# A fused feed-forward, attention, feed-forward kernel on one core: four ring slots, halved quad loads, and the shift rows copied through GpSimd's queue

## The chip, the core and the metric

The kernel runs on one core of a Trainium2 chip. The metric is the device time of one execution in microseconds (us), the median of several runs. Everything happens in one launch: TensorE (PE) does the matrix products, VectorE (DVE), ScalarE (ACT) and GpSimd (POOL) the element-wise work, and SyncE (SP) issues all copies between the chip's memory and the on-chip buffer (SBUF). Products accumulate in eight banks of a second buffer (PSUM, `ps`).

## What is computed

The reference, cut to its frame (x has 2 x 512 rows of 512 columns, 32 heads of 16 columns, a hidden width of 1792):

```
x = x + 0.5 * ffn(layernorm(x))       # nx = rmsnorm(.) * ln_w;  silu(nx Wg) * (nx Wu) Wd
x = x + attention(layernorm(x))       # below
x = x + 0.5 * ffn(layernorm(x))

qkv = clip(x Wqkv, -8, 8);  q, k = layer norms of q and k with weights and biases
scores = q k^T / 4 + slope[h] * (key - query), masked above the diagonal
out = softmax(scores) v Wo
```

All of it is in float32. The kernel splits every float32 operand of the large products into a high part that TensorE takes exactly and a low rest (`_hi`, `_lo`), and makes three products of them.

## The kernel before

Both feed-forwards are long runs of 128x512 products with the weights arriving in pieces of 512 or 256 KB (`load_piece`, three raw slots). Between them lies attention, which the change touches.

**The stacks and the ring.** The normalised q and k, turned so that head columns lie on partitions, are written to a scratch tensor in the chip's memory, `stacks` (`write_staged`), beside ten constant rows for the slopes and positions. Attention works in 16 groups G of four heads, eight for each half of the batch. Two groups make a quad; `load_quad` brings the 2 x 106 rows of 8 KB of a quad (heads e = 0 and e = 1, operands a = 0 and a = 1) into one of three ring slots with eight copies. A slot is loaded again when the second scores of its last group are done.

**Two score passes.** A group needs its row maxima before its probabilities. In step s (`for s in STEPS`, five parts i in each) TensorE makes the first scores of group s, VectorE takes their maxima (`take_max`), and `shift(s)` writes the maxima as a high and a low part into `mcols` (L975, L976). In step s + 1, part 1, TensorE turns them (`turn_shift`, L1277) and ScalarE takes them to `m_t` (`take_shift`, L720). Then four copies of 4 KB carry them into rows 52 and 53 of the ring (`load_shift`, L440), where they act as one more row of the product. In step s + 2, part 0, `mask_second` waits for these four copies (`shift_loaded`), and from there TensorE makes the second scores of the group, ScalarE their exponentials (L712) and TensorE the products with v (L1294).

**Who issues what.** SyncE's program is one list in a fixed order (`attention_loads`): after the writes and the first two quads, for each step the shift copies of group s - 1, and in some steps a quad behind them. In the first steps writes of the second half's `staged` stand there too. All of it goes through SyncE's one queue. ScalarE makes the high parts of four weight pieces at the end of steps 9, 10, 14 and 15 (`split_high`, L634), GpSimd the low parts (`split_low`, L547). GpSimd has nothing else to do in attention until step 16, where it takes the reciprocal roots for the next normalisation (`norm_tile`, L528 and L529); ScalarE scales with them at part 2 of that step (`scale_tile`, L641), between exponentials.

Of the kernel before, what the change touches and what calls it, by code (L numbers as in the profile page):

```python
# [28 lines left out]
P = 128  # L29
# [16 lines left out]
RAW = 3  # L46
# [7 lines left out]
RINGS = 3  # L54
# [4 lines left out]
QUAD_DMAS = 8 * 16  # L59
WRITES = 4 * 16  # L60
# [110 lines left out]
def quad_count(Q):  # L171

    return QUAD_DMAS * (Q // RINGS + 1)

# [11 lines left out]
def build(nc, x_in, w_gu, w_down, w_qkv, w_out, ln_w, qk_norm, con, out):  # L186
    persistent = ExitStack()
    with persistent:
# [58 lines left out]
        ring = [at(offset, f"ring{p}", [P, 2, QT, KC, P], F32R) for p, offset in enumerate((88960, 105344, 147392))]  # L247
# [9 lines left out]
        xt_hi2 = at(163776, "xt_hi2", [P, KC, B * S], F32R)  # L257
        xt_lo2 = at(180160, "xt_lo2", [P, KC, B * S], F32R)
# [4 lines left out]
        act_hi2 = at(88960, "act_hi2", [P, SLOTS, B * S], F32R)  # L263
# [7 lines left out]
        stacks = nc.dram_tensor("stacks", (B, 2, 8, 40, KC * S), F32R, kind="Internal").ap()  # L271
# [127 lines left out]
        def _(sp):  # L399
# [6 lines left out]
            def write_staged(t):  # L406
# [3 lines left out]
                for kind, a, row in ((0, 0, 0), (1, 0, HD), (2, 1, HD), (3, 1, 0)):  # L410
# [3 lines left out]
            def load_quad(Q):  # L414

                b, i, p = Q // 4, Q % 4, phys_of(Q)
                if Q == 0:
                    sp.wait_ge(con_saved, 64)
                elif Q == 2:
                    sp.wait_ge(v_done, TILES)  # L420
                elif Q >= RINGS:
                    sp.wait_ge(b_filled, NU * (2 * (Q - RINGS) + 2))
                for s in range(QT):
                    sp.wait_ge(written[s], WRITES * (b + 1))
                for e in range(2):
                    for a, to, row, n in ((0, 0, 0, HD), (0, HD, 0, SCORED - HD), (1, 0, 0, 2 * HD),
                                          (1, 2 * HD, HD, SHIFTED - 2 * HD)):
                        rows = slice(ROWS * e + to, ROWS * e + to + n)
                        sp.dma_start(ring[p][rows, a].rearrange("p t k n -> p (t k n)").bitcast(F32),
                                     stacks[b, a, 2 * i + e, row:row + n].bitcast(F32)).then_inc(quad_loaded[p], 16)  # L430

            def load_shift(G):

                p = phys_of(quad_of(G))
                sp.wait_ge(m_taken, G + 1)
                for e in range(2):
                    rows = slice(ROWS * e + SCORED, ROWS * e + SHIFTED)
                    for j in range(2):
                        first = HD * e + 8 * j
# [3 lines left out]
            def attention_loads():  # L443

                for t in range(QT):
                    write_staged(t)
# [995 lines left out]
```

## Time and profile before

| | |
|---|---|
| median of 3 runs | 761.49 us (760.24 to 765.45) |
| profiled execution, its own time | 761.64 us |
| its span, first to last instruction | 759.9 us |
| TensorE busy / VectorE / GpSimd / ScalarE | 720.2 / 311.9 / 264.8 / 226.3 us |
| mean granted TensorE clock | 0.987 |

The span is the time between the first and the last instruction of the profiled execution; 1.7 us of its own time lie around it. Busy times of the engines overlap. The granted clock is the share of full speed (2.4 GHz) that TensorE was allowed. Attention's 16 steps lie between 320 and 510 us.

### The profile page before, as it was taken

To read this page: it belongs to the slowest core of one execution; us is meant where nothing else is said; L and a number is where in the kernel's file an instruction comes from. 1 tells how busy PE (TensorE), PEld (TensorE's weight loads), DVE (VectorE), ACT (ScalarE), POOL (GpSimd) and SP (SyncE) were. 2 spreads that over 40 slices of the span, in tenths; PEclk is the share of its full clock that TensorE was granted. 3 is DMA by queue.
4 is the path that set the end of the run, shared out by engine and by line. 5 is a ranking of instruction groups with operands and counts; after the bars stand their busy time and mean duration, and the time that the engine had idled before them with its cause. 6 is when DMAs were issued, how large, how long until landed. Compare 5 with 4: busy or idle time off the path is not lost.

```text
span 759.9 us, 10792 instructions
## 1 busy us (share of the span) xinstructions
PE 720.2 (95%) x4346; PEld 548.1 (72%) x4346; DVE 311.9 (41%) x507; ACT 226.3 (30%) x364; POOL 264.8 (35%) x240
## 2 busy tenths in 40 slices
PE   3999999999999999997989799989999999999998
PEld 1788888888888888764545456548888888888886
DVE  6521211122135576475767866666312111132111
ACT  4412110021201156514655644573321200121200
POOL 4666640056546366500000200132466520166400
PEclk9999999999999999997989999999999999999999
DMA  7122210022212115857444452010132200031011
GB/s 276 57 83 84 65 47 15 1 68 64 76 56 92 49 43 166 154 184 175 84 85 91 88 115 56 3 44 1 49 104 60 81 27 1 1 110 43 1 55 56
DMA packets 19490, 55.24 MB, mean 73 GB/s; under 512 B 2736, under 2 KB 3248, under 8 KB 17712
## 3 DMA queue, kind: packets, MB, share of 16 engines
q1 hardware_dynamic: 19440, 54.54, 25.3%
q8 instruction: 35, 0.57, 0.3%
q14 instruction: 15, 0.12, 0.1%
HBM read 43.79 MB, written 11.80 MB: 73 GB/s over the span
## 4 chain that ended last, share of the span: by engine, by line
PE 83%; DMA 5%; DVE 3%; ACT 3%; SPq 3%; issue 2%; POOL 1%; ACTq 0%; DVEq 0%
PE ps L1055 23%; PE ps L1057 23%; PE ps L1056 23%; DMA ring<-m_t 4%; PE ps L1294 3%; PE ps L1244 2%; PE ps L1220 2%; ACT probs L712 2%; SPq L440 2%; PE ps L1230 1%; PE ps L1331 1%; SPq L411 1%; DMA x<-x_in 1%; PE ps L1332 1%; PE ps L1338 1%
## 5 line engine op out<-in xcount | busy, mean ns | idle before, releaser
L1055 PE MATMUL ps<-xt_hi,gu_hi 128*128 128x512 f32 x448 | 176.5, 394 | 0.3 <-issue 0.2
L1057 PE MATMUL ps<-xt_lo,gu_hi 128*128 128x512 f32 x448 | 175.1, 391 | 0.0
L1056 PE MATMUL ps<-xt_hi,gu_lo 128*128 128x512 f32 x448 | 174.2, 389 | 0.0
L563 POOL TENSOR_TENSOR act_lo<-act_f,act_hi 128x512 fp32r<-128x512 f32 x56 | 72.8, 1300 | 178.6 <-ACT act_hi L660 178.4
L885 DVE TENSOR_TENSOR act_f<-ps,silu_g 128x512 f32<-128x512 f32 x56 | 38.7, 691 | 225.2 <-PE ps L1057 134.7
L650 ACT ACTIVATE silu_g<-ps 128x512 f32<-128x512 f32 x56 | 33.6, 600 | 300.5 <-PE ps L1057 300.5
L547 POOL TENSOR_TENSOR gu_lo<-raw,gu_hi 128x1024 fp32r<-128x1024 f32 x28 | 69.6, 2484 | 96.6 <-ACT gu_hi L634 58.5
L712 ACT ACTIVATE probs<-ps 128x1024 f32<-128x1024 f32 x80 | 80.3, 1024 | 68.0 <-PE ps L1230 68.0
L1057 PEld LDWEIGHTS ps<-xt_lo,gu_hi 128*128 128x128 f32 x448 | 84.1, 188 | 18.6
L1055 PEld LDWEIGHTS ps<-xt_hi,gu_hi 128*128 128x128 f32 x448 | 84.2, 188 | 18.4 <-issue 1.6
L1056 PEld LDWEIGHTS ps<-xt_hi,gu_lo 128*128 128x128 f32 x448 | 84.1, 188 | 17.7
L962 DVE TENSOR_REDUCE row_max<-ps 128x2 f32<-128x768 f32 (+1 forms) x96 | 79.4, 865 | 37.4 <-PE ps L1244 37.4
L1056 PE MATMUL ps<-wd_hi,act_lo 128*128 128x512 f32 x224 | 88.1, 393 | 0.0
L1055 PE MATMUL ps<-wd_hi,act_hi 128*128 128x512 f32 x224 | 88.1, 393 | 0.0
L1057 PE MATMUL ps<-wd_lo,act_hi 128*128 128x512 f32 x224 | 87.3, 390 | 0.0
L874 DVE SCALAR_TENSOR_TENSOR x<-ps,x 128x512 f32<-128x512 f32 x40 | 27.6, 691 | 125.7 <-PE ps L1057 117.7
L1055 PEld LDWEIGHTS ps<-wd_hi,act_hi 128*128 128x128 f32 x224 | 42.1, 188 | 9.5
L1057 PEld LDWEIGHTS ps<-wd_lo,act_hi 128*128 128x128 f32 x224 | 42.1, 188 | 9.2
L1056 PEld LDWEIGHTS ps<-wd_hi,act_lo 128*128 128x128 f32 x224 | 42.1, 188 | 8.9
L1294 PE MATMUL ps<-probs,vext 128*17 128x256 f32 (+3 forms) x512 | 46.8, 463 | 1.6 <-ACT probs L712 1.6
L1220 PE MATMUL ps<-ring 52*128 52x512 f32 (+3 forms) x256 | 37.6, 353 | 6.3 <-ACT probs L712 4.5
L547 POOL TENSOR_TENSOR wo_lo<-raw,wo_hi 128x1024 fp32r<-128x1024 f32 x2 | 4.7, 2360 | 109.7 <-ACT wo_hi L634 109.7
(104 smaller groups left out, 898.5 us busy)
## 6 DMA issues: line engine op xcount, KB each, us to landing
raw<-w_gu SPq DMA_DIRECT2D x28, 512.0 KB, 3.2
stacks<-staged SPq DMA_DIRECT2D x32, 256.0 KB
raw<-w_down SPq DMA_DIRECT2D x28, 256.0 KB, 2.6
ring<-stacks SPq DMA_DIRECT2D x16, 288.0 KB
ring<-stacks SPq DMA_DIRECT2D x16, 256.0 KB
raw<-w_qkv SPq DMA_DIRECT2D x6, 512.0 KB, 3.2
ring<-stacks SPq DMA_DIRECT2D x16, 176.0 KB
x<-x_in SPq DMA_DIRECT2D x8, 256.0 KB, 7.6
```

What stands on the lines that cost most here:

```text
L547: nc.gpsimd.tensor_tensor(lo, v, hi.bitcast(F32), ALU.subtract).then_inc(piece_lo, 1)
L563: nc.gpsimd.tensor_tensor(act_los[f][:, slot_of(c), at], act_fs[f][:, n % 2, :], act_his[f][:, slot_of(c), at].bitcast(F32), ALU.subtract) ...
L650: nc.scalar.activation(silu_gs[f][:, n % 2, :], ps[:, 2 * (n % 2), :], ACT.Silu).then_inc(silu_done, 1)
L712: nc.scalar.activation(probs[:, idx % PROBS, 0:2 * w].rearrange("p (e n) -> p e n", e=2), ps[:, bank:bank + 2, 0:w], ACT.Exp).then_inc(exp ...
L874: nc.vector.scalar_tensor_tensor(out=x[:, t, :], in0=ps[:, bank, :], scalar=scale, in1=x[:, t, :], op0=ALU.mult, op1=ALU.add).then_inc(x_u ...
L885: nc.vector.tensor_tensor(act_fs[f][:, n % 2, :], ps[:, 2 * (n % 2) + 1, :], silu_gs[f][:, n % 2, :], ALU.mult).then_inc(act_f_ready, 1)
L962: last = nc.vector.tensor_reduce(row_max[:, G % 2, :, j, qt], ps[:, bank:bank + 2, col:col + w], mybir.AxisListType.X, ALU.max)
L1055: nc.tensor.matmul(dst, w[0], v[0], start=first, stop=False)
L1056: nc.tensor.matmul(dst, w[1], v[0], start=False, stop=False)
L1057: return nc.tensor.matmul(dst, w[0], v[1], start=False, stop=last)
L1220: nc.tensor.matmul(ps[:, bank + e, col:col + w].rearrange("p (t n) -> p t n", n=P), ring[p][rows, 0, qt, block_of(G, j), :], ring[p][rows, ...
L1294: last = nc.tensor.matmul(ps[32 * s:32 * s + VW, PV, kc * P:S], vext[:, b, kc, head_of(G, e, j), :], probs[:, (NU * G + i) % PROBS, e * wi ...
```

## The change

- The ring has four slots instead of three, at other addresses; the buffers of the second feed-forward that lay there move.
- The ten constant rows of a slot no longer go through `stacks`: they are kept once in `con_rows` and loaded once into each slot (`load_constant`). A quad is then 2 x 96 rows, in copies of 16, 32, 32 and 16 rows.
- A quad is loaded in two halves (e = 0, e = 1), one in each of two consecutive steps; quads 3 to 7 begin one step earlier than before. The remaining writes of `staged` are spread over steps 1 to 3.
- `load_shift` moves from SyncE's program to GpSimd's. SyncE only waits for `m_taken` in its place.
- The high parts of the four weight pieces move from ScalarE to GpSimd (`split_both`), behind `load_shift` of the same step.
- In step 16, `load_shift(15)` stands ahead of the three `norm_tile` in GpSimd's program.
- The high part of the maxima (L975) is taken with `tensor_tensor` max of m and m instead of a copy.
- ScalarE's program names `take_output` ahead of `take_shift`; as they stand in different parts of a step their order stays.

```diff
@@ -51,12 +51,13 @@
...
-RINGS = 3
+RINGS = 4
...
+FIRST_DMAS = 12 * 16
...
@@ -244,7 +245,7 @@
...
-        ring = [at(offset, f"ring{p}", [P, 2, QT, KC, P], F32R) for p, offset in enumerate((88960, 105344, 147392))]
+        ring = [at(offset, f"ring{p}", [P, 2, QT, KC, P], F32R) for p, offset in enumerate((88960, 105344, 163776, 180160))]
...
@@ -268,7 +269,8 @@
...
-        stacks = nc.dram_tensor("stacks", (B, 2, 8, 40, KC * S), F32R, kind="Internal").ap()
+        con_rows = nc.dram_tensor("con_rows", (8, CON_ROWS, KC * S), F32R, kind="Internal").ap()
+        stacks = nc.dram_tensor("stacks", (B, 2, 8, 2 * HD, KC * S), F32R, kind="Internal").ap()
...
@@ -403,60 +405,66 @@
...
-            def write_staged(t):
+            def write_staged(t, parts=range(4)):
                 b, s = t // QT, t % QT
                 sp.wait_ge(z_staged, 2 * (t + 1))
-                for kind, a, row in ((0, 0, 0), (1, 0, HD), (2, 1, HD), (3, 1, 0)):
+                for kind in parts:
+                    a, row = ((0, 0), (0, HD), (1, HD), (1, 0))[kind]
                     sp.dma_start(stacks[b, a, :, row:row + HD, 512 * s:512 * s + 512].bitcast(F32),
                                  staged[:, s, kind].rearrange("p k n -> p (k n)").bitcast(F32)).then_inc(written[s], 16)
-            def load_quad(Q):
+            def load_constant(p, e):
+                for a, n in ((0, 4), (1, CON_ROWS - 4)):
+                    rows = slice(ROWS * e + 3 * HD, ROWS * e + 3 * HD + n)
+                    sp.dma_start(ring[p][rows, a].rearrange("p t k n -> p (t k n)").bitcast(F32),
+                                 con_rows[2 * p + e, 4 * a:4 * a + n].bitcast(F32)).then_inc(quad_loaded[p], 16)
+            def load_quad(Q, e):
                 b, i, p = Q // 4, Q % 4, phys_of(Q)
-                if Q == 0:
-                    sp.wait_ge(con_saved, 64)
-                elif Q == 2:
-                    sp.wait_ge(v_done, TILES)
+                if Q in (2, 3):
+                    sp.wait_ge(qk_done, 2 * TILES)
                 elif Q >= RINGS:
                     sp.wait_ge(b_filled, NU * (2 * (Q - RINGS) + 2))
                 for s in range(QT):
                     sp.wait_ge(written[s], WRITES * (b + 1))
-                for e in range(2):
-                    for a, to, row, n in ((0, 0, 0, HD), (0, HD, 0, SCORED - HD), (1, 0, 0, 2 * HD),
-                                          (1, 2 * HD, HD, SHIFTED - 2 * HD)):
-                        rows = slice(ROWS * e + to, ROWS * e + to + n)
-                        sp.dma_start(ring[p][rows, a].rearrange("p t k n -> p (t k n)").bitcast(F32),
-                                     stacks[b, a, 2 * i + e, row:row + n].bitcast(F32)).then_inc(quad_loaded[p], 16)
-            def load_shift(G):
-                p = phys_of(quad_of(G))
-                sp.wait_ge(m_taken, G + 1)
-                for e in range(2):
-                    rows = slice(ROWS * e + SCORED, ROWS * e + SHIFTED)
-                    for j in range(2):
-                        first = HD * e + 8 * j
-                        sp.dma_start(ring[p][rows, 0, :, block_of(G, j), :].bitcast(F32),
-                                     m_t[first:first + 8, G % 2, :].bitcast(F32)).then_inc(shift_loaded[G % 2], 16)
+                for a, to, row, n in ((0, 0, 0, HD), (0, HD, 0, 2 * HD), (1, 0, 0, 2 * HD), (1, 2 * HD, HD, HD)):
+                    rows = slice(ROWS * e + to, ROWS * e + to + n)
+                    sp.dma_start(ring[p][rows, a].rearrange("p t k n -> p (t k n)").bitcast(F32),
+                                 stacks[b, a, 2 * i + e, row:row + n].bitcast(F32)).then_inc(quad_loaded[p], 16)
             def attention_loads():
+                sp.wait_ge(x_updated, FFN_UPDATES)
+                sp.wait_ge(con_saved, 16)
+                for p in range(2):
+                    load_constant(p, 0)
+                    load_constant(p, 1)
                 for t in range(QT):
                     write_staged(t)
-                load_quad(0)
-                load_quad(1)
+                for Q in range(2):
+                    for e in range(2):
+                        load_quad(Q, e)
                 write_staged(QT)
                 write_staged(QT + 1)
+                load_quad(2, 0)
+                load_constant(2, 0)
+                load_constant(2, 1)
                 for s in range(1, NG + 1):
-                    load_shift(s - 1)
+                    sp.wait_ge(m_taken, s)
                     if s == 1:
-                        write_staged(QT + 2)
-                        write_staged(QT + 3)
-                    if s == 2:
-                        load_quad(2)
-                    if s >= 4 and s % 2 == 0 and s // 2 + 1 < QUADS:
-                        load_quad(s // 2 + 1)
+                        load_quad(2, 1)
+                        write_staged(QT + 2, (0, 1))
+                    elif s == 2:
+                        write_staged(QT + 2, (2, 3))
+                        write_staged(QT + 3, (0, 1))
+                    elif s == 3:
+                        write_staged(QT + 3, (2, 3))
+                        load_constant(3, 0)
+                        load_constant(3, 1)
+                    if s >= 3 and (s + 3) // 2 < QUADS:
+                        load_quad((s + 3) // 2, (s + 1) % 2)
...
@@ -468,10 +476,7 @@
...
-            for b in range(B):
-                for a, (first, n) in enumerate(((0, 4), (4, CON_ROWS - 4))):
-                    sp.dma_start(stacks[b, a, :, 2 * HD:2 * HD + n].bitcast(F32),
-                                 con[:, first:first + n]).then_inc(con_saved, 16)
+            sp.dma_start(con_rows.bitcast(F32), con).then_inc(con_saved, 16)
...
@@ -546,6 +551,14 @@
...
+            def split_both(p):
+                n = piece_no[p]
+                v, hi, _ = piece_views(p)
+                pool.wait_ge(raw_loaded[n % RAW], 16 * (n // RAW + 1))
+                nc.gpsimd.tensor_copy(hi, v).then_inc(piece_hi, 1)
+                split_low(p)
...
@@ -602,15 +615,32 @@
...
+            def load_shift(G):
+                p = phys_of(quad_of(G))
+                pool.wait_ge(m_taken, G + 1)
+                for e in range(2):
+                    rows = slice(ROWS * e + SCORED, ROWS * e + SHIFTED)
+                    for j in range(2):
+                        first = HD * e + 8 * j
+                        nc.gpsimd.dma_start(ring[p][rows, 0, :, block_of(G, j), :].bitcast(F32),
+                                     m_t[first:first + 8, G % 2, :].bitcast(F32)).then_inc(shift_loaded[G % 2], 16)
             for s in STEPS:
-                for i in range(NU):
-                    if (s, i) == (NG, 3):
-                        for t in range(3):
-                            norm_tile(2, t)
+                if 1 <= s <= NG:
+                    load_shift(s - 1)
+                if s == NG:
+                    for t in range(3):
+                        norm_tile(2, t)
                 if s in WO_AT:
-                    split_low(WO_PIECES[WO_AT[s]])
+                    if WO_AT[s] == 0:
+                        for n in range(QT):
+                            pool.wait_ge(written[n], WRITES * B)
+                    split_both(WO_PIECES[WO_AT[s]])
                 if s in GU_AT:
-                    split_low(("gu", 1, GU_AT[s]))
+                    if GU_AT[s] == 0:
+                        pool.wait_ge(v_done, TILES)
+                    split_both(("gu", 1, GU_AT[s]))
...
@@ -754,12 +784,6 @@
...
-                if s in WO_AT:
-                    for n in range(QT):
-                        act.wait_ge(written[n], WRITES * B)
-                    split_high(WO_PIECES[WO_AT[s]])
-                if s in GU_AT:
-                    split_high(("gu", 1, GU_AT[s]))
...
@@ -972,7 +996,7 @@
...
                 dve.wait_ge(max_taken, NU * (G + 1))
-                link(nc.vector.tensor_copy(split[:, :, :, 0, :], m))
+                link(nc.vector.tensor_tensor(split[:, :, :, 0, :], m, m, ALU.max))
                 nc.vector.tensor_tensor(split[:, :, :, 1, :], m, split[:, :, :, 0, :].bitcast(F32),
                                         ALU.subtract).then_inc(m_ready, 1)
...
```

Left out: the new addresses of the second feed-forward's buffers (`xt_hi2` and `xt_lo2` on slots 0 and 1, `act_hi2` on slots 2 and 3).

## Rows read from the trace of the kernel before

**Rows 1.** The page's busy times of each engine, share of the span and count.
```profile
PE 720.2 (95%) x4346; PEld 548.1 (72%) x4346; DVE 311.9 (41%) x507; ACT 226.3 (30%) x364; POOL 264.8 (35%) x240
```

**Rows 2.** The waits: engine, line, releaser, us in total, times, longest.
```profile
PE ps L1244 <- DMA ring<-m_t: 10.8, 6, 3.8
```

**Rows 3.** Stretches between turned maxima (L1277): length, busy times, granted clock, DMA share, GB/s.
```profile
342.35:425.32 82.97, 72.08 (x873) 39.27 (x869) 57.58 (x87) 45.30 (x58) 2.34 (x1) 0.90 0.50 105
355.88:366.21 10.33, 10.08 (x113) 5.57 (x110) 6.75 (x11) 5.35 (x8) 0.00 (x0) 0.78 0.33 67
405.83:414.39 8.56, 8.26 (x113) 4.63 (x110) 6.75 (x11) 5.44 (x8) 0.00 (x0) 1.00 0.50 91
414.39:425.32 10.93, 8.38 (x114) 4.63 (x110) 8.82 (x12) 6.46 (x9) 2.34 (x1) 1.00 0.47 95
434.64:446.74 12.10, 10.23 (x114) 5.61 (x114) 8.77 (x13) 5.50 (x9) 0.00 (x0) 0.86 0.75 152
```

**Rows 4.** The chain that ended last: start, us, what.
```profile
399.83 3.73 DMA ring<-m_t
...
417.33 5.75 DMA ring<-m_t
```

**Rows 5.** The timeline of an undisturbed step (start, us, engine, line).
```profile
406.55 0.25 ACT L720 ACTIVATE m_t<-ps 32x128 fp32r<-32x128 f32 x1
...
406.82 2.56 SPq L440 DMA_DIRECT2D ring<-m_t  x4
...
412.19 0.11 PEld L1244 LDWEIGHTS ps<-before_half,ident_half 64*128 64x128 bf16 x4 [0.21 <-issue]
```

**Rows 6.** The timeline at the shift of group 0, and TensorE's wait for group 10.
```profile
334.13 2.67 SPq L440 DMA_DIRECT2D ring<-m_t  x4
...
338.11 0.60 PE L1063 MATMUL ps<-ident_bf 128*128 128x512 bf16 x2
...
340.16 0.26 PE L1244 MATMUL ps<-before_half,ident_half 64*128 64x64 bf16 x4 [1.45 <-DMA ring<-m_t]
...
444.54 0.26 PE L1244 MATMUL ps<-before_half,ident_half 64*128 64x64 bf16 x4 [0.82 <-DMA ring<-m_t]
```

**Rows 7.** The timeline where weight pieces are split, steps 9, 10, 14 and 15.
```profile
421.03 2.34 POOL L547 TENSOR_TENSOR wo_lo<-raw,wo_hi 128x1024 fp32r<-128x1024 f32 x1 [101.07 <-ACT wo_hi L634]
421.68 1.72 DVE L975 CAST mcols<-row_max 128x16 fp32r<-128x16 f32 x1
...
434.64 0.33 PE L1277 MATMUL ps<-ident_r,mcols 128*128 128x128 f32 x1 [0.70 <-DVE mcols L976]
...
483.10 0.51 PE L1220 MATMUL ps<-ring 52*128 52x512 f32 x2 [0.69 <-ACT probs L712]
...
495.54 0.33 PE L1277 MATMUL ps<-ident_r,mcols 128*128 128x128 f32 x1 [1.36 <-DVE mcols L976]
```

**Rows 8.** The timeline at the start: GpSimd and VectorE with operands in SBUF.
```profile
19.58 2.39 POOL L547 TENSOR_TENSOR gu_lo<-raw,gu_hi 128x1024 fp32r<-128x1024 f32 x1 [2.32 <-ACT gu_hi L634]
...
19.95 2.56 DVE L823 SCALAR_TENSOR_TENSOR y<-x,mean_var,lnw_row 128x512 f32<-128x512 f32 x1
```

**Rows 9.** The timeline of step 16, the start of the last normalisation.
```profile
495.90 0.27 ACT L720 ACTIVATE m_t<-ps 32x128 fp32r<-32x128 f32 x1 [0.29 <-PE ps L1277]
...
496.39 0.75 POOL L528 TENSOR_SCALAR rstd<-mean_var 128x1 f32<-128x1 f32 x1 [1.15 <-DVE mean_var L806]
...
497.23 0.55 POOL L529 TENSOR_TENSOR rstd<-rstd,power 128x1 f32<-128x1 f32 x1
...
498.15 0.72 ACT L641 ACTIVATE y<-y,rstd 128x512 f32<-128x512 f32 x1 [0.71 <-POOL rstd L529]
```

**Rows 10.** Prices of single instructions (ns min/median/max), and of a store to landing (us).
```profile
L440 SPq DMA_DIRECT2D ring<-m_t x64: 597/612/1044, 334.1 to 498.1; - x64
...
L634 ACT ACTIVATE gu_hi<-raw x4: 1045/1054/1057, 8.6 to 491.7; 128x1024 fp32r<-128x1024 f32 x4
...
out<-x SPq DMA_DIRECT2D x8, 256.0 KB, 2.0
```

More of the change, by code:

```diff
@@ L171, in quad_count @@
 def quad_count(Q):
-    return QUAD_DMAS * (Q // RINGS + 1)
+    return FIRST_DMAS + QUAD_DMAS * (Q // RINGS)
 def block_of(G, j):
@@ L255, in build @@
         probs = at(212928, "probs", [P, PROBS, 1024], F32)
-        xt_hi2 = at(163776, "xt_hi2", [P, KC, B * S], F32R)
-        xt_lo2 = at(180160, "xt_lo2", [P, KC, B * S], F32R)
+        xt_hi2 = at(88960, "xt_hi2", [P, KC, B * S], F32R)
+        xt_lo2 = at(105344, "xt_lo2", [P, KC, B * S], F32R)
         gu_hi2 = at(147392, "gu_hi2", [P, 2, 2, KC, P], F32R)
@@ L262, in build @@
         act_f2 = at(125824, "act_f2", [P, 2, 512], F32)
-        act_hi2 = at(88960, "act_hi2", [P, SLOTS, B * S], F32R)
+        act_hi2 = at(163776, "act_hi2", [P, SLOTS, B * S], F32R)
         act_lo2 = at(196544, "act_lo2", [P, SLOTS, B * S], F32R)
@@ L743, in _ @@
                         exp(s - 2, i)
+                    if i == 0 and s >= 3:
+                        take_output(s - 3)
                     if i == 1 and 1 <= s <= NG:
                         take_shift(s - 1)
-                    if i == 0 and s >= 3:
-                        take_output(s - 3)
                     if i == NU - 1 and 0 <= s - FIRST_OUT < QT:
```

## The prediction

> **What bounds the kernel now.** I read the page's busy times first: TensorE is busy 720.2 of 759.9 us [rows 1], so a change that leaves its work alone can win only some of the 40 us in which it stands still, and what a slow clock adds to its busy time. In attention the list of waits shows one releaser that this change touches: `mask_second` (L1244) waits six times for the shift copies, 10.8 us together [rows 2].
>
> The stretches from one turned maximum to the next show what that is worth. The undisturbed step takes 8.56 us at full clock [rows 3]. The eight steps from 342.35 to 425.32 take 82.97 us, 14.5 more than eight times that. Of the six waits 1.45 us belong to group 0 and 0.82 to group 10 [rows 6], so 8.5 us of these 14.5 are waiting. The other 6.0 are work at the lower of TensorE's two levels, 1.2 GHz: the mean granted clock of the eight steps is 0.90, and one that has hardly a wait in it, at 0.78, takes 10.33 us [rows 3].
>
> Why are the copies late? In the undisturbed step SyncE issues the four in 2.56 us, and TensorE, at 412.19, does not wait for them [rows 5]. On the chain that ended last the fourth copy lands 3.73 to 5.75 us after its issue began [rows 4], in steps in which a quad's eight copies stand ahead of it in SyncE's queue. So the budget can be read: `m_t` is ready at 406.80 and the copies are due at 412.19, 5.4 us later [rows 5]. For group 0 it is 334.13 to 338.71, 4.6 us [rows 6]. From group 10 on it is longer: from the turned maxima at 434.64 [rows 3] to 443.72, where TensorE's wait begins [rows 6], are 9.1 us, against 6.4 in the undisturbed step (405.83 to 412.19).
>
> **What is removed.** The shift copies leave the queue in which the quads stand, a quad shrinks from 212 to 192 rows of 8 KB and comes in halves, one a step. I remove all that the late copies cost: 14.5 (eight steps) + 1.45 (group 0) + 0.8 (group 10) = 16.8 us.
>
> **What the copies cost on GpSimd.** No copy of this trace is issued there. Below, I bound one issue by the cheapest on SyncE, 0.60 us, above by the dearest of the same copy, 1.04 [rows 10]. I take 1.04: GpSimd takes 2.34 us for a subtraction of a weight piece [rows 7] whose copy takes ScalarE 1.05 [rows 10], so its own way through work is the slower one. From the end of the last issue to the landing, a store lands 2.0 us after its issue [rows 10], some 1.4 after an issue of 0.6 ends; with a quad in flight in the same queue it was 3.73 - 0.6 = 3.1 [rows 4]. In a queue of its own the copy is nearer the first; I take 1.7, since the half quad starts at the same `m_taken` and moves beside it. Then the copies land 0.05 + 4 x 1.04 + 1.7 = 5.9 us after `m_t`, 0.5 over the budget.
>
> So the wait does not vanish, it becomes small and regular: groups 1 to 9 wait 0.5 each, 4.5 us; group 0 waits 5.9 - 4.6 = 1.3; later groups not at all. A step at the lower clock costs 1.8 us (10.33 - 8.56); not every wait brings one, since the step from 414.39, 2.4 us longer than 8.56, ran at 1.00 [rows 3]. For nine waits of 0.5 us I put one, rounded to 2.0. Put back: 4.5 + 1.3 + 2.0 = 7.8 us.
>
> **The splits that move to GpSimd.** ScalarE loses four instructions of 1.05 us [rows 10]. One of them stands ahead of an exponential for which TensorE waits 0.69 us [rows 7]; the others lie beside waits for something else. GpSimd takes over the high part, 1.05 us (ScalarE's price) to 2.34 (the subtraction's), in front of the low part, both behind the four copies: it is done 4.2 + 1.05 + 2.34 = 7.6 to 8.9 us after `m_t`. VectorE's write of the maxima meets GpSimd's subtraction: at 421.68 L975 took 1.72 us for 16 columns, until GpSimd's 421.03 + 2.34 was over, and for two more such meetings TensorE waited 0.70 and 1.36 us [rows 7]. In step 9 the write comes 7.3 us after the step's start (414.39 [rows 3] to 421.68), `m_t` 1.0 after it (405.83 to 406.80), so GpSimd is busy until 8.6 to 9.9: it still meets. The one at 421.68, which so far lay beside a wait for copies, now shows, 0.8, and the 0.70 of step 10 stays. Step 15 is longer, 12.4 us from 483.10 to 495.54 [rows 7], so 2.5 us more than 8.56 and the wait in it; its write comes some 9.8 after the start, where GpSimd is about done, and I take 1.1 of the 1.36 as won. Sum: 0.7 + 1.1 - 0.8 = 1.0 us won.
>
> Does the maximum in place of the copy at L975 avoid that meeting? The start of the kernel has a VectorE instruction with two operands in SBUF, L823: begun 0.37 us behind a GpSimd subtraction it took 2.56 us and ended 0.54 after that [rows 8]. The Trainium skill says the same (SBUF — State Buffer, section Who interferes with whom): a VectorE instruction with two SBUF inputs contends with a GpSimd instruction that reads SBUF. By that rule the new form waits as the old one did; were it free of it, 0.8 + 0.7 would be won on top and the sum below would be 754.1.
>
> **What moves in step 16.** `load_shift(15)` now stands ahead of three `norm_tile` on GpSimd. So far the first root was done at 497.78, 1.6 us after `m_t` (496.17), and ScalarE scaled with it 0.37 later, having waited 0.71 [rows 9]. Now it comes after four issues: 4.2 + 1.3 (its two instructions [rows 9]) + 0.1 = 5.6 us after `m_t`, 4.0 later. ScalarE takes its instructions in order, with the exponentials of groups 14 and 15 behind the scaling, and TensorE has little else then: all 4.0 us are on the path. At SyncE's price of an issue it would be 2.3.
>
> **At nothing:** the constants (eight copies into slots 0 and 1 ahead of `write_staged(0)`, on a queue that idles for staged tiles there), the new order of SyncE's list (a quad is due a full step after its second half), the fourth slot itself, the moved buffers. If the second half came late instead, `first_scores` would wait for it, where it never did; the half has over 8 us.
>
> **The sum.** 761.64 us (the profiled execution: span 759.9 and 1.7 around; 0.02% from the median) - 16.8 - 1.0 + 7.8 + 4.0 = 755.6; I say **755.5 us**, 0.8% below the median. Under 1%, 7.6 us, a measurement of this kernel (760.24 to 765.45) tells little from no change.
>
> **Rivals.** *A: the copies fit.* If GpSimd issues at SyncE's price (0.61) they land 0.05 + 2.4 + 1.7 = 4.2 us after `m_t`, within every budget: nothing is put back but 2.3 us in step 16, and the time is 761.64 - 16.8 - 1.0 + 2.3 = 746. For it: they are the same 4 KB copies; against: GpSimd's own instructions are slow for their size.
>
> *B: slower than before, a copy that lands late in every step.* Before, only the steps in which a quad was in flight waited; now a half quad is in flight in every step, and starts with the copies. If they share the engines so that the last lands as on the chain, 3.73 to 5.75 us after its issue began [rows 4], the total is 0.05 + 3 x 1.04 + 3.73 = 6.9 us, or 8.9: groups 1 to 9 wait 1.5 to 3.5 each (13.5 to 31.5), group 0 2.3 to 4.3, and two to five steps fall to the lower clock (4 to 9). That gives 761.64 - 17.8 + 4.0 + 19.8 = 768, up to 793; I put it at 773. It decides from a total of 6.4 us: there nine waits of 1.0, group 0's 1.8 and 3 for the clock eat up the 13.8 that are left of the gain after step 16. A slow issue does the same: 1.3 us each gives 7.0. The Trainium skill speaks for B (DMA: Bandwidth & Descriptors, section Issuing engines are not separate DMA queues): copies issued by different engines run on the same 16 DMA engines and interleave. The undisturbed step [rows 5] had no quad in flight and cannot contradict it.
>
> **Chances and range.** Forecast (750 to 763) 0.44; A (744 to 749) 0.26; B (764 and above) 0.30. Faster by over 1% (below 753.9) is A and a quarter of the forecast, 0.37; slower by over 1% (above 769.1) is most of B, 0.25; the rest 0.38. The range is 745 to 777: it leaves out the lowest part of A and B's upper third. The likeliest case alone has 750 to 763.
>
> **What the profile after would show.** Four issues on GpSimd's queue right behind each `m_t`, of about 1 us; TensorE's waits at L1244 for `ring<-m_t` as many small ones (some ten, 0.5 us) instead of six of up to 3.8; steps 1 to 8 at 9.0 to 9.1 us, mostly at clock 1.00; L975 long only in steps 9 and 10; in step 16 ScalarE's L641 waiting some 4 us for GpSimd's root. The forecast is wrong if the issue on GpSimd is below 0.85 us (A) or over 1.2 (B), if the landing behind it takes more than 2.5 us, or if steps 1 to 8 find another bound above 8.56, VectorE's maxima first.

## The result, and the profile after

The changed kernel takes **779.29 us** (776.61 to 783.61, 4 runs) beside 761.70 for the kernel before: a ratio of 1.0204, interval [1.0163, 1.0245]. It is slower, by 1.6 to 2.5%; the forecast was 755.5, with a range that ended at 777. Rival B happened, with a second loss beside it that was put at nothing. The profiled execution took 776.61 us, 14.97 more than that of before.

Four stretches of the two traces hold the 14.97; a step is counted from one turned maximum to the next. The first turned maximum comes 2.7 us earlier (330.79 after, 333.48 before). From the first to the last turned maximum attention takes 171.83 us in place of 162.06, +9.8. From there to the first product of the second feed-forward it is 17.86 in place of 14.98, +2.9. From that product to the start of the last, the feed-forward takes 4.9 more.

The busy times of the page after, to be read beside [rows 1]:

```profile
PE 728.9 (94%) x4346; PEld 550.7 (71%) x4346; DVE 309.8 (40%) x507; ACT 222.3 (29%) x360; POOL 303.4 (39%) x308
```

TensorE is busy 8.7 us longer with the same 4346 instructions, and stands still 6.2 us longer (span less busy time): both halves of the loss are in this line. GpSimd's 68 new entries are the 64 copies and four high parts.

The waits after, which answer to [rows 2] (L1268 is `mask_second`); the second line is from the waits of step 16 alone (502.62 to 521), where L671 is ScalarE's scaling:

```profile
PE ps L1268 <- DMA ring<-m_t: 21.2, 9, 6.7
...
ACT y L671 <- POOL rstd L534: 2.9, 1, 2.9
```

The copies were to be waited for less; it is 21.2 us in nine waits in place of 10.8 in six. One is group 0's (6.7), the other eight share 14.5.

Next the eleven steps 0 to 10, in which quads are loaded (length; busy times of PE, PEld, DVE, ACT, POOL; granted clock, DMA share, GB/s; as [rows 3]). The row of before is new here, as every kernel below is read against it:

```profile
333.48:446.75 113.27, 97.75 (x1154) 54.16 (x1154) 81.61 (x121) 61.12 (x77) 4.72 (x2) 0.91 0.52 115
```

```profile
330.79:455.85 125.06, 101.29 (x1154) 56.19 (x1154) 79.26 (x121) 59.26 (x75) 30.96 (x48) 0.88 0.46 103
```

Eleven undisturbed steps would be 94.2, 90.9 of them busy and 3.3 idle [rows 3]. The excess is 19.1 before and 30.9 after. Of the 30.9, 20.5 are idle time of TensorE (23.8, length less PE, in place of 3.3) and 10.4 busy time of the same products, at a mean granted clock of 0.88.

One late group shows how it comes about. The timeline after, step 7, answers to [rows 5]:

```profile
412.95 0.25 ACT L750 ACTIVATE m_t<-ps 32x128 fp32r<-32x128 f32 x1
...
413.23 10.26 SPq L435 DMA_DIRECT2D ring<-stacks  x5
...
413.49 2.17 POOL L626 DMA_DIRECT2D ring<-m_t  x4 [8.17 <-ACT m_t L750]
...
420.00 0.26 PE L1268 MATMUL ps<-before_half,ident_half 64*128 64x64 bf16 x4 [1.32 <-DMA ring<-m_t]
```

`m_t` is ready at 413.20. SyncE begins the half quad 0.03 us later, GpSimd the copies 0.29 later. The four issues take 2.17 us and end at 415.66, but the copies land at 420.00, 6.8 us after `m_t` and 4.3 after the last issue. TensorE is done with its other work at 418.68, 5.5 us after `m_t`, and waits 1.32.

For GpSimd's copies the trace holds the time from the start of each one's issue to its landing, the signal that it is done: first from 340 to 440, where a half quad is beside them, then from 462 to 496 (groups 12 to 14), where none is:

```profile
DMA to landing us min/median/max: 3.0/5.2/6.2
...
DMA to landing us min/median/max: 1.6/1.7/1.7
```

The second feed-forward is seen best in its gate products, in count, ns (min/median/max) and first and last start. Before:

```profile
L1055 PE MATMUL ps<-xt_hi,gu_hi x224: 387/389/504, 510.5 to 717.0; 128*128 128x512 f32 x112
```

After:

```profile
L1079 PE MATMUL ps<-xt_hi,gu_hi x224: 393/398/496, 520.5 to 731.5; 128*128 128x512 f32 x112
```

The same products from first to last take 211.0 us in place of 206.5, with the granted clock at 1.00 in both.

### The profile page after: what moved, and what is told of

It is laid out like the page before. It is cut to its first block, busy times and chain, and to the rows that moved or that the text cites. A ratio compares the mean times of both kernels' runs of the same rounds, so it can differ in the third digit from the quotient of the medians.

```text
span 774.8 us, 10835 instructions
## 1 busy us (share of the span) xinstructions
PE 728.9 (94%) x4346; PEld 550.7 (71%) x4346; DVE 309.8 (40%) x507; ACT 222.3 (29%) x360; POOL 303.4 (39%) x308
## 4 chain that ended last, share of the span: by engine, by line
PE 81%; DMA 8%; POOL 3%; ACT 3%; DVE 2%; issue 2%; SPq 0%; ACTq 0%; DVEq 0%
PE ps L1079 23%; PE ps L1081 23%; PE ps L1080 22%; DMA ring<-m_t 7%; PE ps L1318 3%; POOL ring L626 2%; PE ps L1268 2%; ACT probs L742 2%; PE ps L1244 1%; PE ps L1254 1%; PE ps L1355 1%; PE ps L1356 1%; PE ps L1362 1%; DVE row_max L986 1%; PE ps L1168 1%
## 5 line engine op out<-in xcount | busy, mean ns | idle before, releaser
L1080 PEld LDWEIGHTS ps<-xt_hi,gu_lo 128*128 128x128 f32 x448 | 84.2, 188 | 19.1
L626 POOL DMA_DIRECT2D ring<-m_t x64 | 35.0, 551 | 138.7 <-ACT m_t L750 138.7
L1268 PE MATMUL ps<-before_half,ident_half 64*128 64x128 bf16 (+2 forms) x320 | 25.8, 242 | 21.3 <-DMA ring<-m_t 21.2
```

What stands on the lines that cost most here:

```text
L626: nc.gpsimd.dma_start(ring[p][rows, 0, :, block_of(G, j), :].bitcast(F32), m_t[first:first + 8, G % 2, :].bitcast(F32)).then_inc(shift_loa ...
L1080: nc.tensor.matmul(dst, w[1], v[0], start=False, stop=False)
L1268: last = nc.tensor.matmul(blocks[:, :, at[h]:at[h] + width[h]], ident_half[rows, ROWS - ROWS * h:ROWS - ROWS * h + P], part.unsqueeze(1).b ...
```

## The experiments

Theory 1 says that a shift copy is late when bulk traffic starts ahead of it or with it, so that the order of starts decides. Its first rival, theory 2, holds GpSimd's queue slow in itself. A separate theory P puts the feed-forward's loss down to the new addresses. The kernel before took 763.4 to 765.0 in these comparisons. "Steps" are the eleven steps 0 to 10 of the profiled execution, "waits" those of TensorE for `ring<-m_t` (us, and times).

| run | us | ratio to before | steps | waits |
|---|---|---|---|---|
| changed kernel | 779.29 | 1.0204 [1.0163, 1.0245] | 125.06 | 21.2 (9) |
| 1 copies on SyncE | 762.41 | 0.9974 [0.9955, 0.9993] | 111.65 | 13.4 (2) |
| 2 half quads after landing | 763.34 | 0.9983 [0.9963, 1.0002] | 110.51 | 11.0 (2) |
| 3 before, copies on GpSimd | 790.54 | 1.0319 [1.0261, 1.0378] | 138.64 | 25.7 (7) |
| 4 roots first | 779.04 (one run) | | 126.35 | 23.5 (10) |
| 5 as 1, old places | 758.93 | 0.9924 [0.9895, 0.9953] | 105.74 | 7.8 (2) |
| 6 before, new places | 768.66 | 1.0050 [1.0031, 1.0069] | 113.01 | 8.5 (5) |
| 7 spread | 764.50 | 1.0013 [0.9990, 1.0036] | 111.84 | none |
| 8 spread, on GpSimd | 776.14 | 1.0146 [1.0105, 1.0188] | 121.60 | 15.2 (8) |
| 9 pair | **745.75** | 0.9751 [0.9726, 0.9776] | 99.34 | 3.6 (1) |
| 10 pair, on GpSimd | 769.10 | 1.0063 [1.0039, 1.0087] | 125.00 | 15.1 (7) |
| 11 pair, quads after issue | 747.65 | 0.9776 [0.9745, 0.9807] | 98.89 | 3.5 (3) |
| 12 pair, on ScalarE | 763.07 | 0.9986 [0.9963, 1.0008] | 114.27 | 9.7 (8) |

### 1 and 2: the copies back on SyncE, or the half quad held back

Run 1 is the changed kernel with the four copies on SyncE again, ahead of the half quad:

```diff
                 for s in range(1, NG + 1):
-                    sp.wait_ge(m_taken, s)
+                    load_shift(s - 1)
...
             for s in STEPS:
-                if 1 <= s <= NG:
-                    load_shift(s - 1)
```

> The changed kernel with one thing undone: the shift copies go back to SyncE's queue, ahead of each half quad. Theory 1 (the copies on GpSimd's queue are late because a half quad, issued at the same moment, is in front of them on the shared DMA engines): here they are in front of it, land within 3.7 to 4.5 us of m_t, TensorE's waits for ring<-m_t fall from 21 us to under 3, the steps from group 1 to 9 take 8.6 to 8.9 us, and the time is 743 to 750. Theory 2 (GpSimd's queue is slow in itself) expects the same here. Rival (halved quads in every step are the trouble, whoever issues the copies): waits of 1 us and more in most steps, 760 or above. If the second feed-forward still takes 250.7 us (first gate product to last down product) instead of 245.8, the moved buffers are to blame for that; if it is back at 245.8, not.

Run 2 leaves the copies on GpSimd and lets SyncE begin a half quad only when they have landed:

```diff
-                    sp.wait_ge(m_taken, s)
+                    sp.wait_ge(shift_loaded[(s - 1) % 2], 64 * ((s - 1) // 2 + 1))
```

> The changed kernel with the copies on GpSimd's queue, but SyncE waits until they have landed before it issues the half quad and the writes of that step. Theory 1: the copies land 3.6 us after m_t in every step, as they did for groups 12 to 14, which had no quad beside them; TensorE's waits for ring<-m_t fall under 3 us and the time is 746 to 754. Theory 2 (GpSimd's queue slow in itself): they still land 7 us after m_t and the time stays above 772.

Both win back 16 to 17 us, and both miss what theory 1 put there, 743 to 750 and 746 to 754. Run 1's time is in its rival's range, but not by the rival's waits in most steps. GpSimd's queue is not slow in itself: in run 2 its copies are late for two groups only. These two, 0 and 3, are late in run 1 as well. The timeline of run 1 around them:

```profile
329.71 1.36 SPq L421 DMA_DIRECT2D ring<-con_rows  x4
331.26 2.71 SPq L445 DMA_DIRECT2D ring<-m_t  x4
...
344.18 0.34 PE L1266 MATMUL ps<-before_half,ident_half 64*128 64x64 bf16 x4 [8.36 <-DMA ring<-m_t]
...
376.21 0.34 PE L1266 MATMUL ps<-before_half,ident_half 64*128 64x64 bf16 x4 [5.01 <-DMA ring<-m_t]
```

Ahead of group 0's copies stand half of quad 2 and the constants of its slot, and ahead of group 3's a write of `staged`, constants and half of quad 3. This is the new order of SyncE's list, which the prediction put at nothing. The other steps of run 1 are 8.55 to 8.58 us long (9.13, 10.26 and 9.14 at their edges): no bound above 8.56 hides there.

### 3: the copies alone

Run 3 moves `load_shift` to GpSimd in the kernel before, and changes nothing else (the edit is the reverse of run 1's).

> The kernel before with one part of the change alone: the shift copies on GpSimd's queue; three slots and whole quads as they were. Theory 1: SyncE now issues a whole quad (1.7 MB) at the moment of m_t in every second step, so in those steps the copies land 7 us and more after m_t, in the steps between at about 3.6 to 5 us; waits for ring<-m_t of 12 to 22 us in all, and a time of 760 to 775. Theory 2: late in every step, also in those without a quad, 775 or above.

It costs 26 us by itself, more than in the changed kernel and more than theory 1's 760 to 775: here the eight copies of a whole quad start beside it, and the steps that have one take 13.7 to 15.9 us. The time is in theory 2's range, yet its mark, copies late in steps without a quad too, is not there: in the step of 382 us, which has none, the copies land 1.6 to 1.7 us after their issue, in that of 366 us, which has one, 5.2 to 9.1.

### 4: step 16

```diff
-                if 1 <= s <= NG:
-                    load_shift(s - 1)
                 if s == NG:
                     for t in range(3):
                         norm_tile(2, t)
+                if 1 <= s <= NG:
+                    load_shift(s - 1)
```

> The changed kernel with the three norm_tile of step 16 ahead of load_shift(15) on GpSimd. If the copies ahead of them cost the end of attention 2.9 us (17.9 us from the last turned maxima to the first gate product, against 15.0 before), this stretch falls to 15 to 16 us, with nothing else changed; if the copies themselves are what TensorE waits for there, it stays at 17 or more.

The stretch from the last turned maximum to the feed-forward stays: 17.7 us (17.9 in the changed kernel). The wait moved. TensorE's longest waits in that stretch of run 4:

```profile
PE ps L1268 <- DMA ring<-m_t: 1.9, 1, 1.9
PE ps L1318 <- ACT probs L742: 1.5, 2, 0.8
```

In the changed kernel ScalarE waits 2.9 us there for the root; with the roots first, the copies are issued behind them and TensorE waits 1.9 for those. On one engine, one of the two has to come second. With the copies on SyncE the stretch is 15.6 (runs 1, 5, 7 and 9).

### 5 and 6: the addresses

Run 5 is run 1 with the second feed-forward's `xt_hi2`, `xt_lo2` and `act_hi2` at their addresses of before and the ring's slots fitted around them. Run 6 is the kernel before with these buffers at the new ones, and with one wait more, as quad 0's slot now lies where the projections' operands lie:

```diff
-        ring = [at(offset, f"ring{p}", [P, 2, QT, KC, P], F32R) for p, offset in enumerate((88960, 105344, 147392))]
+        ring = [at(offset, f"ring{p}", [P, 2, QT, KC, P], F32R) for p, offset in enumerate((163776, 180160, 147392))]
...
-        xt_hi2 = at(163776, "xt_hi2", [P, KC, B * S], F32R)
-        xt_lo2 = at(180160, "xt_lo2", [P, KC, B * S], F32R)
+        xt_hi2 = at(88960, "xt_hi2", [P, KC, B * S], F32R)
+        xt_lo2 = at(105344, "xt_lo2", [P, KC, B * S], F32R)
...
-        act_hi2 = at(88960, "act_hi2", [P, SLOTS, B * S], F32R)
+        act_hi2 = at(163776, "act_hi2", [P, SLOTS, B * S], F32R)
...
+                    sp.wait_ge(qk_done, 2 * TILES)
```

> The kernel of e1 (copies back on SyncE's queue) with the second feed-forward's buffers at the addresses that they had before and the ring slots in the freed order; the constants of slots 2 and 3 can therefore be loaded early, so six of their copies leave the queue's first steps. Theory P (the addresses of the buffers cost 4.9 us in the second feed-forward): from the first gate product to the last down product 245.8 us again, and 755 to 758 in all. Rival (the slower products come from something else in the change, such as the stage before): 250.7 us still, 761 to 763.

> The kernel before with the buffers alone moved: xt_hi2 and xt_lo2 to 88960 and 105344, act_hi2 to 163776, the first two ring slots to 163776 and 180160; everything else as it was. Theory P: 250.7 us from the first gate product to the last down product and 4.9 us more in all, 0.6%; attention unchanged. Rival: no change.

Run 6 is 4.7 us slower than before, and its eleven steps are not: they take 113.01 us, though the first turned maximum comes 1.8 us later, behind the new wait. Its gate products run from 512.1 to 723.2, 211.1 us, as in the changed kernel. From the first gate product to the last down product it takes 250.7 us, as after the change; the kernel before and run 5 take 245.8. Theory P holds, though run 5, at 758.93, ends just above the 758 put there. Which of the three buffers does it was not tried.

### 7 and 8: SyncE's list spread out

Run 7 takes run 5 and spreads quads and writes so that nothing large stands ahead of a copy. Run 8 is run 7 with the copies on GpSimd.

```diff
-                load_quad(2, 0)
...
+                    if 1 <= s <= 4:
+                        load_quad(2 + (s - 1) // 2, (s + 1) % 2)
+                    if s <= 5:
+                        write_staged(QT + 1 + s // 2, (2, 3) if s % 2 else (0, 1))
+                    if s >= 6 and s // 2 + 1 < QUADS:
+                        load_quad(s // 2 + 1, s % 2)
```

> The kernel of e5 with the first steps of SyncE's list spread: half of the write of tile 5 and no half quad ahead of the first shift, then in each of steps 1 to 4 one half quad and half a write, in step 5 half a write, from step 6 on one half quad a step. Theory 1 (a copy waits for what the shared engines hold when it is issued): the waits of group 0 (8.4 us in e1) and of group 3 (5.0 us) were backlog of the same queue and go; steps 0 to 9 take 8.6 to 9.5 us, no slow stretch of the clock is left but perhaps one, and the time is 739 to 746. Rival (those two waits have another cause, such as the tiles not being ready): they stay, 755 or above.

> The kernel of e7 with one thing changed: the shift copies on GpSimd's queue, SyncE's half quads issued at the same m_taken. Theory 1: the copies land some 7 us after m_t wherever a half quad is beside them and 3.6 where none is; nine or more waits of 1.5 to 2 us, some stretches at the lower clock, step 16 longer by 2 us, together 17 to 27 us more than e7. Rival (with the traffic spread the queue no longer matters): within 4 us of e7.

Run 7 has no wait for the copies, as theory 1 said, and gains nothing, which it did not say (739 to 746). From quad 4 on a half is issued one step later than in the change, and the first scores find it missing:

```profile
PE ps L1233 <- DMA ring<-stacks: 8.8, 3, 3.3
```

Quad 0 also came late, as its slot lay where the projections' operands lie: the first turned maximum comes at 337.6. A wait was removed and another put in its place, by my schedule. Run 8 shows the price of the copies on GpSimd again, 11.6 us, less than the 17 to 27 of theory 1; in it the first scores do not wait for the stacks, for which run 7's waited 8.8.

### 9: the version that the runs point to

Copies on SyncE, the old addresses, slots 0 and 3 where nothing of the projections lies, and halves from step 5 on as early as in the change:

```diff
-        ring = [at(offset, f"ring{p}", [P, 2, QT, KC, P], F32R) for p, offset in enumerate((163776, 180160, 88960, 105344))]
+        ring = [at(offset, f"ring{p}", [P, 2, QT, KC, P], F32R) for p, offset in enumerate((88960, 163776, 180160, 105344))]
...
+                    if (s + 3) // 2 < QUADS:
+                        load_quad((s + 3) // 2, (s + 1) % 2)
+                    if s <= 4:
+                        write_staged(QT + 1 + s // 2, (2, 3) if s % 2 else (0, 1))
+                    if s == 4:
+                        write_staged(QT + 3, (2, 3))
```

> The version that the runs so far point to: copies on SyncE ahead of the half quads, buffers of the second feed-forward at their old addresses, and the two backlogs of SyncE's queue taken apart without the two losses of the spread version: slots 0 and 3 lie where nothing of the projections lies, so that quad 0 needs no wait for them, and from step 5 on a half quad goes one step earlier. Theory 1 (TensorE stands still only when bulk traffic stands ahead of the copies, or a half quad is due; the addresses cost 4.9 us): no wait for ring<-m_t above 1 us, none of the first scores for the stacks, the second feed-forward's products 245.8 us, the first step beginning at 331 to 334, steps of 8.6: 758.9 (old places) - 6.2 - 1.6 - some 6 for the earlier first step + 0 = 742 to 750. Rival (the ring's other addresses or four slots cost something of their own in attention, or each wait removed comes back as another): 755 to 762, with steps 1 to 8 longer than 8.7 without a wait for a DMA in them.

745.75 us, 2.5% under the kernel before and in the range of theory 1. One of its points missed: group 0 still waits 3.6, behind what stands ahead of its copies in SyncE's list. Its steps 2 to 10, which were to be 8.6:

```profile
352.86:431.11 78.25, 75.20 (x989) 42.07 (x985) 63.52 (x100) 49.99 (x65) 10.13 (x6) 1.00 0.54 122
```

Nine steps in 78.25 us are 8.69 each at full clock, with more bytes a second than before. So the rest of the change is worth having, though the runs do not tell the four slots, the halves, the list and the splits apart; what undid it was when the copies started beside the half quads, what stood ahead of groups 0 and 3, and where the buffers lay.

### 10 to 12: what a queue of its own is worth

Run 10 is run 9 with the copies on GpSimd. Run 11 is run 10 with one wait more: SyncE begins a half quad when GpSimd has issued the four copies, not when they have landed:

```diff
                 if 1 <= s <= NG:
                     load_shift(s - 1)
+                    nc.gpsimd.memset(mark[:, s - 1:s], 0.0).then_inc(shift_issued, 1)
...
-                    sp.wait_ge(m_taken, s)
+                    sp.wait_ge(shift_issued, s)
```

> The pair version of the run before (745.75, ratio 0.975) with one thing changed: the copies of the maxima issued by GpSimd, each at the same moment as SyncE begins the half quad of the step. Theory 1 (the GpSimd copies lose to bulk traffic that starts with them): waits for ring<-m_t of 12 to 20 us and 757 to 765. Rival A (with the bulk spread evenly a step, copies in a queue of their own fit): 744 to 748.

> As the other, but SyncE begins a step's half quad only when GpSimd has issued the four copies (a word set by GpSimd behind them), not when they have landed. Theory O (what counts is the order in which the copies reach the DMA engines; ahead of the half quad they land as on SyncE's queue): waits for ring<-m_t under 5 us, 745 to 749. Theory F (the engines serve the two queues by turns, whichever came first, so that copies with bulk traffic beside them are late as long as any of it is moved before they land): the copies still land some 6 us or more after the maxima, 752 to 762.

In the step of 399 us in run 10 SyncE's half quad begins 0.27 us ahead of GpSimd's first issue; in run 11's of 397 us it begins 2.31 us behind it. Run 10 takes 769.10 us, 4 above theory 1's range (its waits, 15.1, lie in theirs), and run 11 takes 747.65. (One of run 11's six executions took 1410.95 us, for a reason that no trace shows, and is not in the ratio; the others lie between 744.69 and 747.96.) The copies of `m_t` from 340 to 440, count and ns of their issues and us from issue to landing, in run 10:

```profile
L620 POOL DMA_DIRECT2D ring<-m_t x32: 544/544/562, 354.1 to 433.9; - x32
...
DMA to landing us min/median/max: 3.2/5.2/6.4
```

And in run 11:

```profile
L622 POOL DMA_DIRECT2D ring<-m_t x40: 544/547/562, 353.1 to 433.5; - x40
...
DMA to landing us min/median/max: 1.6/2.0/4.3
```

The issue costs the same, the queue is the same, as many bytes move in a step. The median landing falls from 5.2 us to 2.0 because the half quad starts behind the copies. Theory F's time (752 to 762) is missed, but its mechanism, engines that serve the two queues by turns, is not refuted. The packets of the four copies (queue q0) and of the half quad (q1) tell why. In run 11's step, from 396.76 to 399.99, all 128 packets of the copies move, and none of the half quad:

```profile
q0 software_dynamic: 128, 0.02, 3.8%
```

In run 10's, from 400.00 to 404.50, they move among those of the half quad:

```profile
q1 hardware_dynamic: 144, 0.66, 68.3%
q0 software_dynamic: 128, 0.02, 4.0%
```

So in run 11's step the copies were through before the bulk moved, and in run 10's they took turns with it, the last landing 4.9 us after its issue in place of 2.3. Run 11 stays 1.9 us behind run 9: its stretch from the last turned maximum to the feed-forward is 18.6 us, with the copies on SyncE 15.6.

Run 12 asks whether it is GpSimd's kind of copy. The four copies are issued by ScalarE behind its own `take_shift`, the half quad at the same moment as in run 10:

```diff
                         take_shift(s - 1)
+                        load_shift(s - 1)
...
+                act.wait_ge(m_taken, G + 1)
...
+                        nc.scalar.dma_start(ring[p][rows, 0, :, block_of(G, j), :].bitcast(F32),
+                                     m_t[first:first + 8, G % 2, :].bitcast(F32)).then_inc(shift_loaded[G % 2], 16)
```

> The pair version with the copies issued by ScalarE's queue, right behind its own instruction that makes the maxima; SyncE begins the half quad at the same moment, as in the run with GpSimd's copies (769.1). It tells why a copy beside a half quad is late. Theory S (any second queue: whatever starts beside bulk traffic waits in turn with it): the copies land 4 us and more after their issue, as on GpSimd, and the waits for ring<-m_t are 10 to 20 us. Theory G (it is GpSimd's own kind of copy, which the page shows as 32 packets for 4 KB where SyncE's are 8): they land some 2 us after their issue, and the waits are under 5 us. The time itself is muddied by four issues among ScalarE's exponentials, 2.4 us a step if each takes what SyncE's does: by G 745 to 760, by S 760 to 785.

The chain of run 12, the last copy of groups 1 to 3 (start, us from its issue to its landing; the five later ones on it took 4.73 to 5.93):

```profile
345.25 4.99 DMA ring<-m_t
...
355.43 5.00 DMA ring<-m_t
...
365.63 5.00 DMA ring<-m_t
```

Five us, beside 1.7 for GpSimd's copy with nothing next to it: theory S holds and G falls, though the waits (9.7) end just under the 10 that S asked for. The four issues of 0.62 us stand ahead of ScalarE's exponentials, for which TensorE waits 10.2 us in the eleven steps (2.5 in run 9). That a TensorE that is later itself finds the copies less late is read from this, not tested. The Trainium skill says that copies of all issuing engines run on the same 16 DMA engines and interleave (DMA: Bandwidth & Descriptors, section Issuing engines are not separate DMA queues). Run 10's step agrees: a queue of its own let the copies in among the half quad's packets, not past them. Run 11 got them past, by starting first.

## Why the prediction was wrong

**The step that failed is the landing**: "In a queue of its own the copy is nearer the first; I take 1.7, since the half quad starts at the same `m_taken` and moves beside it." The reason given for 1.7 is the reason for the delay. With nothing beside it the last copy lands some 1.1 us after its issue ends (1.7 less 0.55); beside a half quad 4.3. The sum held both numbers, the store with nothing beside it and the copy with a quad in its queue, and went near the lower one because the queues were two. The right bound was the chain's 3.73 to 5.75 [rows 4], which rival B used: measured from the start of the last issue, as there, it was 4.8. The chain of before has one longer still, which the prediction left out; it belongs to group 10:

```profile
437.26 7.24 DMA ring<-m_t
```

The budget was right: 5.4 us said, 5.5 measured (TensorE done at 418.68).

**The issue on GpSimd** was taken at 1.04 us and is 0.55, below the lower bound of 0.60. That an engine is slow in arithmetic said nothing about how it issues copies. By this term alone rival A would have come true; run 10 against run 11 shows that the landing, not the issue, decided. The total was 6.8 us after `m_t`, in place of 5.9, and past the 6.4 from which B was to decide. That B's own 6.9 comes so near is in part luck: its issues were 0.5 us each too dear, its landing 1.1 too short.

**Removed and put back.** 16.8 removed and 7.8 put back were to leave the steps some 9 us shorter. Steps 0 to 10 became 11.8 longer: eight waits of 1.8 in place of nine of 0.5, group 0's 6.7 in place of 1.3, and a clock of 0.88 over all eleven, where one slow stretch of 2.0 us was expected. Steps 1 to 8 found no other bound above 8.56 (run 1). Run 9, with another list and the old addresses, shows how much of the gain was there: 13.9 us (113.27 to 99.34).

**The splits.** The 1.8 us of the two late splits came: without ScalarE's high parts the last two steps ahead of the last turned maximum went from 13.06 and 11.90 to 12.11 and 10.83, 2.0 together. The two meetings of L975 with GpSimd that were left in the sum, 0.8 and 0.7, did not happen: the new line, L999, took at most 0.18 us, as the issues were cheap, the steps long, and GpSimd was done in time. That the new form still waits is seen in run 1, where it begins beside GpSimd's subtraction and ends with it:

```profile
372.08 1.39 DVE L997 TENSOR_TENSOR mcols<-row_max 128x16 fp32r<-128x16 f32 x1
```

```profile
371.10 2.34 POOL L563 TENSOR_TENSOR wo_lo<-raw,wo_hi 128x1024 fp32r<-128x1024 f32 x1
```

373.47 and 373.44: so the rule of SBUF — State Buffer (Who interferes with whom) that the prediction took from the Trainium skill held here.

**Step 16** was right in mechanism. ScalarE's wait for the root grew from 0.71 to 2.93, 2.2 us; the prediction's 4.0 rested on the dear issue, and its 2.3 "at SyncE's price" is the measured one. Another 0.6 us of that stretch is there with the copies on SyncE too (15.6 beside 14.98), and its cause was not traced.

**At nothing** hid two losses. The moved buffers cost 4.9 us (245.8 to 250.7, run 6); without them the kernel would have been near 774 (an estimate, 779.29 less 4.9), inside the range and still on B's side. SyncE's new list put bulk traffic ahead of groups 0 and 3 (run 1). The first step's earlier start, 2.7 us, was a gain not forecast.

## What to carry to other kernels

A small copy that others wait for wants to start ahead of bulk traffic, and another issuing engine does not give it that; where two queues start at the same semaphore, let the bulk one wait for the small one's issue. Price such a copy with the traffic that will be beside it, not with the row of a copy that had none. And when a change moves buffers, compare the lengths of the products that read them before putting the move at nothing.

## What the hardware showed that I had not expected

- **The buffers' addresses change the rate of float32 products.** The gate products above, 128x512 each, take 389 ns (median) at full granted clock with the buffers at the old addresses, 398 in the changed kernel and 394 in run 6, where the buffers alone moved; over the feed-forward's 1008 products it is 4.9 us in both.
- **GpSimd issues a copy in 0.55 us**, faster than SyncE (0.61) and ScalarE (0.62), but its queue makes more packets of it. The page after has, for 64 copies of 4 KB,

```profile
q0 software_dynamic: 2048, 0.28, 0.4%
```

  32 a copy. In run 12, ScalarE's queue has 10:

```profile
q10 hardware_dynamic: 640, 0.26, 0.2%
```

  SyncE's has 10 too (40 for four copies in run 9 from 455 to 460 us), not the 8 that stand in the expectation of run 12. The number of packets made no visible difference to the landing of the last copy, some 5 us from GpSimd and from ScalarE beside a half quad.
- **Standing still and a slow clock do not go together in size.** In steps 0 to 10 TensorE stands still 17.6 us in run 10, at a mean granted clock of 0.82, and 21.1 us in run 12, at 0.97:

```profile
330.50:455.50 125.00, 107.42 (x1153) 58.86 (x1153) 78.56 (x121) 59.93 (x75) 30.92 (x48) 0.82 0.47 107
```

```profile
330.94:445.21 114.27, 93.18 (x1153) 52.36 (x1153) 79.69 (x121) 58.82 (x75) 11.39 (x8) 0.97 0.48 118
```

  TensorE's busy time for the same products is 14.2 us longer in run 10, more than the 3.5 us that run 12 stands still longer. Why the one clock fell and the other hardly did stays open.
